# Top-2 router: the order of two ScalarE copies within a group of tokens

### Which function is being tuned?

```python
def _L1_ffn_ref(inputs, rw1, rb1, rw2, rb2, W1, b1, W2, b2):
    xf = inputs.reshape(T, D)                                  # layernorm(x)
    score = jax.nn.relu(xf @ rw1 + rb1) @ rw2 + rb2            # 128 -> 512 -> 8
    _, topi = jax.lax.top_k(score, TOP_K)
    mask = jnp.zeros(score.shape, bool).at[jnp.arange(T)[:, None], topi].set(True)
    gate = jax.nn.softmax(jnp.where(mask, score, -jnp.inf), axis=-1)
    out = jnp.zeros_like(xf)
    for e in range(N_EXPERTS):
        h = jax.nn.relu(xf @ W1[e] + b1[e])
        y = h @ W2[e] + b2[e]
        out = out + gate[:, e:e + 1] * y
```

### What does the change do?

In ScalarE's turn g, the copy of group g+1's transposed tokens now stands ahead of the copy of group g-1's parts. No instruction is added or removed, and no wait is changed.

```diff
             for g in range(NG):
                 act.wait_ge(parts_ps, after(g - 2))
                 relu_hidden(g % 2, rb1, lambda f: 4 * g + f)
+                if g + 1 < NG:
+                    copy_top(g + 1)
                 if g:
                     copy_parts(g - 1)
-                if g + 1 < NG:
-                    copy_top(g + 1)
             copy_parts(NG - 1)
```

### Where does the old version spend its time?

How to read it: one execution, slowest core, us unless ns; L and a number is a source line. 1 busy time by engine, 2 the same in 40 slices (tenths; PEclk the granted TensorE clock), 3 DMA queues, 4 the chain that set the end, 5 groups by cost and what they waited for, 6 DMA issues and landing times.

```text
span 1189.2 us, 15845 instructions
## 1 busy us (share of the span) xinstructions
PE 738.1 (62%) x3989; PEld 488.0 (41%) x3989; DVE 795.5 (67%) x2282; ACT 536.9 (45%) x1169; POOL 625.9 (53%) x646
## 2 busy tenths in 40 slices
PE   2559999999777400000159846776678467888780
PEld 1124544545445300000127634554434157777770
DVE  2799989889843338888820077999945975444445
ACT  3347676677455500000014316777645334444444
POOL 1799999999943400000057632444421237777770
PEclk9779999999988555555559969999889569999996
DMA  3876565564310150000051120000010001111117
GB/s 101 212 160 141 128 154 113 133 148 97 94 44 18 36 132 0 0 0 0 0 179 54 48 75 1 1 0 1 1 45 28 1 18 49 49 49 49 49 50 220
DMA packets 68283, 79.54 MB, mean 67 GB/s; under 512 B 7520, under 2 KB 42720, under 8 KB 68224
## 3 DMA queue, kind: packets, MB, share of 16 engines
q1 hardware_dynamic: 61568, 65.21, 22.3%
q0 software_dynamic: 6656, 13.64, 3.7%
HBM read 31.71 MB, written 13.57 MB: 38 GB/s over the span
## 4 chain that ended last, share of the span: by engine, by line
issue 30%; PE 28%; POOL 18%; DVE 13%; ACT 7%; DMA 4%; SPq 0%; DVEq 0%; POOLq 0%; ACTq 0%
POOL top_d L1951 5%; POOL x_rows L1941 5%; DVE hid L1640 4%; PE ps L754 4%; PE ps L710 3%; PE ps L939 3%; PE ps L853 3%; PE ps L720 2%; PE ps L870 2%; PE ps L698 2%; DVE hid L1739 2%; POOL decays L1847 2%; POOL arena L1838 2%; DMA x_rows<-y_d,decays 1%; POOL norm_rs L1826 1%
## 5 line engine op out<-in xcount | busy, mean ns | idle before, releaser
L818 PE MATMUL ps<-digits,count 128*128 128x16 f16 x56 | 10.9, 194 | 141.0 <-DVE xT L1504 141.0
L1884 POOL TENSOR_TENSOR xT<-dispatch,decays 128x512 f16<-128x512 f32 x2 | 2.0, 1046 | 183.0 <-DVE decays L1565 183.0
L1941 POOL DMA_INDIRECT x_rows<-y_d,decays x72 | 77.6, 1078 | 30.8 <-issue 21.6
L1918 POOL TENSOR_TENSOR hid<-hid 128x512 f32<-128x512 f32 (+3 forms) x48 | 47.9, 997 | 78.1 <-DVE hid L1640 52.3
L1640 DVE RECIPROCAL hid<-hid 128x512 f32<-128x512 f32 (+3 forms) x32 | 83.1, 2619 | 7.8 <-ACT hid L1193 7.5
L1838 POOL TENSOR_TENSOR arena<-moe_w,k_slots 128x512 f32<-128x512 f32 x64 | 81.4, 1272 | 12.5 <-DMA moe_w<-v_sb 12.5
L1951 POOL DMA_INDIRECT top_d<-x_rows,decays x72 | 71.4, 992 | 28.7 <-issue 18.9
L1357 DVE TENSOR_TENSOR_SCAN decay_rows<-ps,decay_rows,arena 128x512 f32<-128x512 f32 x64 | 81.0, 1268 | 4.4 <-POOL arena L1838 4.4
L1245 ACT ACTIVATE hid<-ps,k_slots 128x128 f32<-128x128 f32 x288 | 81.7, 373 | 2.7 <-PE ps L998 2.7
L1847 POOL TENSOR_TENSOR arena<-decay_rows,q_quads 128x512 f32<-128x512 f32 x64 | 81.0, 1272 | 2.9 <-DVE decay_rows L1357 2.6
L1136 ACT ACTIVATE xT<-xT 128x512 f16<-128x512 f16 x2 | 1.2, 620 | 178.9 <-POOL xT L1884 178.9
(11 more groups left out here) (283 smaller groups left out, 2107.2 us busy)
## 6 DMA issues: line engine op xcount, KB each, us to landing
moe_w<-v_sb SPq DMA_DIRECT2D x128, 256.0 KB, 4.9
X<-in_L_attn_x_dram SPq DMA_DIRECT2D x4, 512.0 KB, 6.0
moe_w<-in_L_ffn_w_dram SPq DMA_DIRECT2D x8, 256.0 KB, 4.8
moe_w<-in_L_ffn_w_dram SPq DMA_DIRECT2D x1, 2048.0 KB, 9.1
tokens_d<-xn SPq DMA_DIRECT2D x8, 256.0 KB, 2.3
decay_rows<-in_L_ffn_W_dram SPq DMA_DIRECT2D x1, 2048.0 KB, 10.3
R<-moe_d SPq DMA_DIRECT2D x4, 512.0 KB, 6.2
y_d<-xn SPq DMA_DIRECT2D x8, 256.0 KB, 2.3
```

Source lines behind the costliest of these rows:

```text
L1918: nc.gpsimd.tensor_tensor(w_sb[:, i % 2, 0:n], gelu_sb[:, i % 2, 0:n], recip_sb[:, i % 2, 0:n], ALU.mult).then_inc(w_ok, 1)
L1941: nc.gpsimd.indirect_dma_start(out=block_x[:, b % 4, :], out_offset=None, in_=y_d, in_offset=bass.IndirectOffsetOnAxis(ap=token_of[:, b:b ...
```

### What were the times without the change?

| what | us |
|---|---|
| median of three runs | 1192.77 (1192.19 to 1193.67) |
| profiled execution: its own time | 1191.26 |
| profiled execution: span | 1189.2 |
| TensorE busy in the span | 738.1 |
| VectorE busy | 795.5 |
| ScalarE busy | 536.9 |
| GpSimd busy | 625.9 |
| router, from its first transposes to the last choice | 865.8 to 930.8 |
| starts of the hidden products of groups 0 to 7 | 867.62, 874.89, 881.23, 888.41, 895.60, 902.78, 909.96, 917.14 |
| VectorE idle before a choice in the steady turns | 1.77 |
| the second layer's parts on the timeline of the third turn | 886.14 to 887.21 |

### Faster or slower?

The edit saved 0.59% of the run time.

The changed kernel takes 1186.62 us (median of 5, 1184.03 to 1187.26), against 1193.36 us (median of 5, 1192.19 to 1194.52) for the one before, measured beside it. The ratio is 0.9941, with a 95% interval from 0.9926 to 0.9955: 6.7 us by the medians, some 5 to 9 by the interval. The profiled executions took 1191.26 and 1184.03 us, with spans of 1189.2 and 1181.9.

A forecast was written before the change was run, and what follows sets the result against it. The router was taken as bound by waits between TensorE and ScalarE, neither full. Six waits of 1.21 us go, 7.3 us: 1192.77 - 7.3 = 1185.5 us; predicted 1185.6, range 1184.0 to 1188.3.

The forecast's parts named there:

- The main cause: In router turns 1 to 6, TensorE's wait for the tokens' copy, 1.21 us a turn, was to vanish with the copy first.
- The parts' copy stands in nobody's way: On ScalarE in the router: moved second, it takes 0.60 us, and the scores need it only 3.70 us later.
- The saving per turn: In the router, TensorE's idle 1.21 us before the next hidden product goes; a turn falls from 7.18 to about 5.97 us.
- VectorE's spare time: In a router turn, VectorE's idle time was to fall from 1.77 us to some 0.56 us.
- the gain should reach the end: Behind the router everything is a serial chain, so the 7.3 us saved in six turns should shorten the whole kernel.
- The serial chain behind the router: Behind the router, the choices and the placing into blocks run serially, so the 7.3 us gain should pass through.
- the moment at which the clock rises in the block stage: In the block stage, it now comes at another time and may take a little of the gain back; no size given.
- A lower clock in the denser turns: In the router's turns, hidden products near 6.01 us instead of 3.70, six costing 13.9 us: about 1199 us; slower 0.02.

### Why was the forecast nearly right, and which step was off?

The forecast was 1185.6 us, 7.3 less than before; 1186.62 was measured, 6.7 less than the kernel beside it.

- **The main cause is shown.** ScalarE copied the next group's transposed tokens only behind the copy of the previous group's parts, and so behind the end of the parts' products. TensorE stood 1.21 us in front of each hidden product of groups 2 to 7. With the order turned round, the trace has no such wait, and a turn takes 5.91 us instead of 7.18. With the order turned round in three of the six turns, the six turns were 3.82 us shorter, half of the 7.65 us that all six save, and the kernel took 1189.81 us against 1192.59 before.
- **Both portions of the wait count.** With the new order, but with ScalarE waiting for the parts before the tokens' copy, a turn took 6.69 us and the kernel 1188.84 against the same 1192.59. So 0.78 us of each turn's 1.27 comes from no longer waiting for the parts, and 0.49 from the parts' copy no longer standing in front.
- **"The parts' copy stands in nobody's way" held in the steady turns.** With that copy done twice in the new order, six turns took 34.59 us against 34.60. It holds for the turns alone: behind the last hidden product the scores wait for the copy directly, and there the doubled copy went with an end of the router of 16.69 us instead of 14.89.
- **The saving per turn was put at 1.21 us and is 1.27.** TensorE's idle time was taken for the whole. The hidden product now starts at 885.20, before the profile's end of the parts at 885.27, which a product that waits for ScalarE never did. The Trainium skill, page "TensorE: Matmul & The Clock Gate", section "Step-by-step: what each phase is for", says that TensorE can pull a weight load ahead of products still in flight; the trace agrees as far as the load of the hidden product's weights also starts at 885.20.
- **VectorE's spare time, its wait for the scores in front of a choice, was put at 0.56 us a turn in the new order;** the trace has 0.48 to 0.49 in front of three of the choices and more in front of the others, so VectorE is close to being the next limit but isn't it.
- **The step that failed is "the gain should reach the end".** In the profiled run 1.22 us of it were lost at the end of the router: from the last hidden product to the counting product, the first product behind VectorE's last choice, it took 14.89 us instead of 13.67. The clock fell to 0.50 at 916.1, 7.2 us after the last hidden product's start (9.8 before the change), so the last parts took 1.94 us instead of 1.07 and the last scores 1.88 instead of 1.17, and VectorE waited 1.13 us for the last group. The forecast looked for the clock only in the steady turns, where it was 1.00 throughout, and in the block stage. With products that nobody reads put into TensorE's gaps at the router's end, the clock held there in the one profile taken, and the same stretch took 13.66 us. That the lower clock made the end longer is read from the trace; that the new order brought the earlier fall is not shown.
- **The serial chain behind the router held.** From the counting product to the end of the span it took 258.4 us before and 258.2 after. The forecast feared for the moment at which the clock rises in the block stage: it came 43.9 us behind the counting product before and 43.5 after.
- **The sum of the router** is therefore -7.65 + 1.22 = -6.4 us, near the 6.7 us of the medians. The profiled pair differs by 7.3 because 0.66 us of it lies ahead of the first changed turn and 0.2 behind the router, where the two kernels do the same. How long the router's end was in the other four timed runs of the changed kernel is not known.
- **A lower clock in the denser turns,** the way to a slower kernel, did not come: the granted clock was 1.00 from 873.6 to 914.0, with TensorE busy for 39.77 of the 40.40 us. Its price was also put too low. The 6.01 us of the first hidden product, taken as the time at the lower level, were at 0.50 only up to 872.3, that is for 4.7 us, and at 1.00 for the rest; by these numbers one wholly at the lower level would take some 7.4 us (an estimate).

### What carries over to other kernels?

When an engine serves two consumers in a row, look at which of its inputs is ready first and which of its outputs is waited for first. Here a copy whose input was ready a microsecond earlier, and whose output TensorE waited for at once, stood behind one that was needed 3.5 us later (the hidden product started at 888.41, the scores at 891.95); in the steady turns, swapping them cost nothing. The gain per turn is the wait that ends last, here TensorE's, up to the spare time of the next engine, and it is multiplied only over the turns in which the order really differs. The end of a shortened stretch may also lie on the other side of a fall of TensorE's clock, as in the profiled run here; so read the granted clock around the end of the stretch, where the gaps between products are, and not only inside it.

### What did the runs show of the hardware that was not expected?

- Two copies of 128x512 from PSUM, each listed with 0.59 to 0.60 us, start 0.49 us apart on ScalarE when nothing has to be waited for. Taking one out of a chain saves 0.49 us.
- The clock's fall at the router's end came at different places: 9.8 us after the start of the last hidden product in the kernel before and in the one with half of the swaps, 8.8 with the wait for the parts put back, 7.2 in the changed kernel, 6.7 with the doubled copy, and 13.7 with the gaps filled. Without the filling, the order of these moments is that of TensorE's idle time in front of the last hidden product (1.21, 1.21, 0.72, none, none).
- The clock's moment also moved where all six kernels do the same. It rose 3.8 to 4.8 us after the start of the first hidden product, and in the block stage 43.5 to 46.0 us behind the counting product; it fell 4.0 to 5.6 us after the start of the last expert's last products. From the counting product to the end of the span it took 257.8 to 260.1 us, so part of the scatter of the runs lies there. The Trainium skill, page "TensorE: Matmul & The Clock Gate", Part 1, section "What's actually happening", calls the window by which the gate decides free-running and says that the same kernel makes its transition at different places from run to run; the trace agrees as far as the rise in the block stage moved by 2.5 us. So the difference between 9.8 and 7.2 us may come from such shifts, or from the work ahead of the end; one profile of each kernel can't tell them apart. That the filled gaps keep the clock up in every run is likewise not shown, since there is one profile with them.
